# Splitting the query loop of an attention and ternary feed-forward kernel into a projection and a tail, one tile apart

## The chip, the cores and the metric

The kernel runs on all eight cores of one Trainium2 chip, each with its own part of the sequence. The time is device microseconds of the slowest core. The cores don't exchange data.

## What is computed

One transformer layer on x of 4 x 4096 x 1024. A gated linear attention with 8 heads of 128, then a layer norm, then a feed-forward block whose weights are quantized to three values and whose activations are quantized to 8 bits, then a second layer norm. The part that matters here is how the queries are made: a projection, and for each head a division by its length.

```python
def _l2norm(u, eps=1e-12):
    n = jnp.sqrt(jnp.sum(u * u, axis=-1, keepdims=True))
    return u / jnp.maximum(n, eps)
q = _l2norm((x @ Wq).reshape(Bb, Tt, H, DK))
k = _l2norm((x @ Wk).reshape(Bb, Tt, H, DK))
v = (x @ Wv).reshape(Bb, Tt, H, DV)
alpha = jax.nn.sigmoid(x @ Wg).reshape(Bb, Tt, H, DK)
def step(S, qkva):
    q_t, k_t, v_t, a_t = qkva
    S = a_t[..., None] * S + k_t[..., None] * v_t[:, :, None, :]
    return (S, jnp.einsum('bhkv,bhk->bhv', S, q_t))
...
x = _layernorm(x + attention(x) @ Wo)
x = _layernorm(x + bitlinear(gelu(bitlinear(x, w1, b1)), w2, b2))
```

## The kernel before

Each core has 2048 positions of its own and 256 positions ahead of them (the state of the recurrence starts from zero there), so 18 tiles of 128 positions; queries are made for the last 16 of them, tiles 2 to 17. The stages follow each other:

- the load of the value weights and of x, transposed (xres, eight blocks of 128 features);
- the value projection of all 18 tiles (L257 to L267);
- the load of the query weights into the same place, and the query loop (L268 to L319), which the change rewrites;
- for each head: keys, gates and their running sums ("prep", build_prep, L349 to L449), and a scan over 36 chunks of 64 positions (L454 to L582). The prep of the next head is handed out in threes between the chunks of the current one. The prep of head 0 stands alone ahead of the first scan. Between heads two chunks of the feed-forward weights are loaded for their mean absolute value, into the buffers lneg and cuml;
- output projection and first norm, with the quantization of the weights beside it (L629 to L782), loads of 256 KB each followed by two DVE instructions (L654 and L659);
- the feed-forward block, tile by tile (L785 to L925).

Instructions are written out once per engine, and each engine runs its own list in order. The class Prog puts the waits in: every instruction names keys that it reads and writes, and waits for the last writer of what it reads, and for the last writer and all readers of what it writes. A key is only a name: two buffers under one key wait for each other, and one buffer under two keys doesn't.

The query loop, for a tile t, all in the order in which it is written:

- PE: 16 matmuls, two halves of eight, into the PSUM banks ps2 and ps3 (L276). ACT copies each half to SBUF, slot t % 2 of lneg, key qtm0 or qtm1 (L281).
- DVE: eight sums of squares, one per head, into nrm[:, 0:8], key nrmq (L286). ACT: their square root into sct[:, 0:8], key sct (L291). DVE: the clamp (L294) and the reciprocal (L297), also sct.
- DVE and PE, head by head: DVE scales the head into cuml[:, 0:1024], key qhatb (L305), PE transposes it in fp32 (L309) into ps2 (heads 0 to 3) or ps3 (heads 4 to 7), the banks of the projection again. After four heads DVE copies the bank to qstg (L313) and SP stores it to the DRAM tensor qscr, 256 KB (L315).

From qscr each head's prep loads its queries (L436). The key weights and gate weights of a head (POOL, L357 and L362) go to the place of the query weights, so that their load waits for the last query projection. The prep of a head also writes its key lengths into nrm (L409) and, for odd heads, the chunk decays into nrm[:, 8:44] (L418); the reciprocals of the key lengths lie in sct from column 24 on (L415).

In the profile the helpers' lines appear for some operations: L64 is a wait, L115 a DMA issue.

Of the kernel before, what the change touches and what calls it, by code (L numbers as in the profile page):

```python
# [10 lines left out]
AF = mybir.ActivationFunctionType  # L11
ALU = mybir.AluOpType
# [118 lines left out]
def build_program(TW=2048, PFX=512):  # L131
    D = 1024
    H8 = 8
# [6 lines left out]
    NTA = TA // 128  # L140
    NTP = PFX // 128
# [27 lines left out]
    with ExitStack() as ctx:  # L169
# [4 lines left out]
        lneg = e(nc.sbuf_tensor("lneg", [128, 4096], F32))  # L174
        cuml = e(nc.sbuf_tensor("cuml", [128, 4096], F32))
        remz = e(nc.sbuf_tensor("remz", [128, 1024], F32))
        yf32 = e(nc.sbuf_tensor("yf32", [128, 1024], F32))
        u1b = e(nc.sbuf_tensor("u1b", [128, 1024], F32))
        pcf = e(nc.sbuf_tensor("pcf", [128, NCA], F32))
        nrm = e(nc.sbuf_tensor("nrm", [128, 8 + 3 * NTA], F32))  # L180
        sct = e(nc.sbuf_tensor("sct", [128, 64], F32))
# [9 lines left out]
        c_idenf = e(nc.sbuf_tensor("c_idenf", [128, 128], F32))  # L191
# [4 lines left out]
        ps = [e(nc.psum_tensor(f"ps{i}", [128, 512], F32)) for i in range(6)]  # L196
# [4 lines left out]
        P = Prog(nc, ctx)  # L201

        vt = biga[:, 0:NTA * 1024]
        qstg = biga[:, NTA * 1024:NTA * 1024 + 2048].bitcast(F32)
# [52 lines left out]
        for t in range(NTA):  # L257
            for half in range(2):
# [8 lines left out]
                    reads=[f"ps{half}"], writes=["vt"])  # L267
        P.dma("POOL", "wload", WQf.rearrange("p (c n) -> p c n", n=1024),  # L268
              dwq.rearrange("(c p) n -> p c n", p=128),
              ["d_wq"], ["sl_wq", "sl_wv"], k=4)  # L270
        for t in range(NTP, NTA):
            tw = t - NTP
            qslot = t % 2
            qa = lneg[:, qslot * 1024:qslot * 1024 + 1024]
            for half in range(2):
                mq = [(lambda q, c=c, t=t, half=half: q.matmul(  # L276
                    ps[2 + half][:, 0:512], xres[c][:, t * 128:(t + 1) * 128],
                    WQf[:, c * 1024 + half * 512:c * 1024 + half * 512 + 512],
                    start=(c == 0), stop=(c == DC - 1))) for c in range(DC)]
                P.group("PE", mq, reads=XR + ["sl_wq"], writes=[f"ps{2 + half}"])  # L280
                P.emit("ACT", lambda q, qa=qa, half=half: q.activation(  # L281
                    qa[:, half * 512:half * 512 + 512], ps[2 + half][:, 0:512],
                    AF.Copy, bias=0.0, scale=1.0),
                    reads=[f"ps{2 + half}"], writes=[f"qtm{qslot}"])
            for h8 in range(H8):
                P.emit("DVE", lambda q, qa=qa, h8=h8: q.scalar_tensor_tensor(  # L286
                    u1b[:, 0:128], qa[:, h8 * 128:(h8 + 1) * 128], 1.0,
                    qa[:, h8 * 128:(h8 + 1) * 128], ALU.bypass, ALU.mult,
                    accum_out=nrm[:, h8:h8 + 1]),
                    reads=[f"qtm{qslot}"], writes=["u1b", "nrmq"])  # L290
            P.emit("ACT", lambda q: q.activation(  # L291
                sct[:, 0:H8], nrm[:, 0:H8], AF.Sqrt, bias=0.0, scale=1.0),
                reads=["nrmq"], writes=["sct"])
            P.emit("DVE", lambda q: q.tensor_scalar(  # L294
                sct[:, 8:8 + H8], sct[:, 0:H8], 1e-12, None, ALU.max),
                reads=["sct"], writes=["sct"])
            P.emit("DVE", lambda q: q.reciprocal(sct[:, 16:16 + H8], sct[:, 8:8 + H8]),  # L297
                   reads=["sct"], writes=["sct"])
            qb = cuml[:, 0:1024]
            for bb in range(2):  # L300
                pv = ps[2 + bb]
                for k4 in range(4):
                    h8 = bb * 4 + k4
                    qh_t = qb[:, h8 * 128:(h8 + 1) * 128]
                    P.emit("DVE", lambda q, qa=qa, h8=h8, qh_t=qh_t: q.tensor_scalar(  # L305
                        qh_t, qa[:, h8 * 128:(h8 + 1) * 128],
                        sct[:, 16 + h8:17 + h8], None, ALU.mult),
                        reads=[f"qtm{qslot}", "sct"], writes=["qhatb"])
                    P.emit("PE", lambda q, qh_t=qh_t, k4=k4, pv=pv: q.transpose(  # L309
                        pv[:, k4 * 128:(k4 + 1) * 128], qh_t, c_idenf[:]),  # L310
                        reads=["qhatb", "c_idenf"], writes=[f"ps{2 + bb}"])
                qsg = qstg[:, bb * 512:bb * 512 + 512]
                P.emit("DVE", lambda q, pv=pv, qsg=qsg: q.tensor_copy(qsg, pv[:, 0:512]),  # L313
                       reads=[f"ps{2 + bb}"], writes=[f"qstg{bb}"])
                P.dma("SP", "qstore",  # L315
                      d_qscr.rearrange("(h t p) n -> t p h n", h=H8, p=128)
                      [tw, :, bb * 4:bb * 4 + 4, :],
                      qsg.rearrange("p (h n) -> p h n", h=4),
                      [f"qstg{bb}"], ["d_qscr"], k=4)  # L319

        mean_jobs = []
        for wi_, dsrc_ in enumerate((dw1t, dw2t)):
# [26 lines left out]
        def build_prep(h8):  # L349
            par = h8 % 2  # L350
# [4 lines left out]
            pkey = f"pcf{par}"  # L355
# [11 lines left out]
            for s0 in range(0, TA, 512):  # L367
# [11 lines left out]
                                        writes=["ps0"]))  # L379
                E(lambda sl=sl, gw=gw: P.emit("ACT", lambda q: q.activation(  # L380
                    F_k[:, sl], ps[0][:, 0:gw], AF.Copy, bias=0.0, scale=1.0),
                    reads=["ps0"], writes=["kdk"]))
                E(lambda sl=sl, gw=gw: P.emit("ACT", lambda q: q.activation(
                    A_ksq[:, sl], ps[0][:, 0:gw], AF.Square, bias=0.0,
                    scale=1.0), reads=["ps0"], writes=["ksq"]))
                E(lambda mg=mg: P.group("PE", mg, reads=XR + ["wgh"],
                                        writes=["ps1"]))
                E(lambda gw=gw: P.emit("ACT", lambda q: q.activation(
                    remz[:, 0:gw], ps[1][:, 0:gw], AF.Exp, bias=0.0,
                    scale=-1.0), reads=["ps1"], writes=["remz"]))  # L390
                E(lambda gw=gw: P.emit("ACT", lambda q: q.activation(
                    F_lng[:, 0:gw], remz[:, 0:gw], AF.Ln, bias=1.0,
                    scale=1.0), reads=["remz"], writes=["lng"]))
                for cc in range(gw // C):
# [7 lines left out]
                        reads=["lng"], writes=["cuml", "qhat"]))  # L402
# [5 lines left out]
                                      writes=["ps0"]))  # L408
            E(lambda: P.emit("ACT", lambda q: q.activation(  # L409
                nrm[:, 8 + NCA:8 + NCA + NTA], ps[0][:, 0:NTA], AF.Sqrt,  # L410
                bias=0.0, scale=1.0), reads=["ps0"], writes=["nrmk"]))
            E(lambda: P.emit("DVE", lambda q: q.tensor_scalar(
                nrm[:, 8 + NCA:8 + NCA + NTA], nrm[:, 8 + NCA:8 + NCA + NTA],
                1e-12, None, ALU.max), reads=["nrmk"], writes=["nrmk"]))
            E(lambda rks=rks, par=par: P.emit("DVE", lambda q: q.reciprocal(  # L415
                rks, nrm[:, 8 + NCA:8 + NCA + NTA]),
                reads=["nrmk"], writes=[f"rk{par}", "sct"]))
            E(lambda pcf_a=pcf_a, pkey=pkey: P.emit(  # L418
                "ACT", lambda q: q.activation(
                    pcf_a, F_cl[:, C - 1:TA:C], AF.Exp, bias=0.0, scale=-1.0),  # L420
                reads=["cuml"], writes=[pkey]))
            for s0 in range(0, TA, 512):
                sl = slice(s0, min(s0 + 512, TA))
                E(lambda sl=sl: P.emit("ACT", lambda q: q.activation(
# [1 line left out]
                    reads=["cuml"], writes=["e1"]))  # L426
                E(lambda sl=sl: P.emit("ACT", lambda q: q.activation(
                    F_e2[:, sl], F_cl[:, sl], AF.Exp, bias=0.0, scale=1.0),
                    reads=["cuml"], writes=["e2"]))
            for s0 in range(0, TA, 512):  # L430
# [4 lines left out]
                    reads=["kdk", "e2"], writes=[kkey]))  # L435
# [6 lines left out]
            for g in range(max(1, TW // 512)):  # L442
# [6 lines left out]
                    reads=["qhat", "e1"], writes=[qkey]))  # L449
# [4 lines left out]
        for h8 in range(NHD):  # L454
# [3 lines left out]
            rkkey, pkey = f"rk{hpar}", f"pcf{hpar}"  # L458
# [3 lines left out]
                   reads=[], writes=["S0"])  # L462
# [126 lines left out]
        for wi in range(2):  # L589
# [5 lines left out]
            reads=["ps4"], writes=["u1b"])  # L595
        for wi in range(2):
# [8 lines left out]
            reads=["wrow"], writes=["wrow"])  # L605
        for wi in range(2):
# [7 lines left out]
               reads=[], writes=["lneg"])  # L614
# [9 lines left out]
               reads=["ps4"], writes=["scp"])  # L624
        P.emit("DVE", lambda q: q.tensor_copy(scp[:, 20:24], ps[4][:, 12:16]),
               reads=["ps4"], writes=["scp"])
# [44 lines left out]
        for t in range(PT):  # L671
# [10 lines left out]
            for half in range(2):  # L682
                for h8 in range(8):
# [5 lines left out]
                    writes=["ps0", "ps1"])  # L689
            for half in range(2):  # L690
# [3 lines left out]
                    accum_out=sct[:, 16 + half:17 + half]),  # L694
                    reads=[f"ps{half}", "u1b"], writes=["remz", "sct"])
# [287 lines left out]
```

## Time and profile before

| | us |
|---|---|
| time, median of 2 runs | 3600.69 |
| the two runs | 3596.01, 3605.38 |
| time of the profiled execution | 3605.1 |
| its span, from the first to the last instruction of the slowest core, core 6 | 3603.6 |
| spans of the eight cores | 3575.2 to 3603.6 |
| PE busy with matmuls, of the span | 1305.2 (36%) |
| DVE busy | 1491.7 (41%) |
| ACT busy | 774.7 (21%) |
| POOL busy | 210.1 (6%) |

The profile is of one execution, on core 6. Engines: PE is TensorE's matmuls, PEld its weight loads, DVE VectorE, ACT ScalarE, POOL GpSimd, SP SyncE; times in a row are microseconds from the start of the span, unless they are named ns. A row of the timeline is a start, a duration, the engine, the line of the kernel, the operation and what it writes and reads, and in brackets how long the engine was idle before it and what released it. The granted clock (PEclk) is the share of TensorE's full clock of 2.4 GHz that it was given: 1.00 is 2.4 GHz, 0.50 is 1.2 GHz.

### The profile page before, as it was taken

The page shows a single profiled execution, that of the slowest core. Times are in us where ns is not written, and L with a number is a line of the kernel's source. Part 1 is how long each engine was busy: PE and PEld are TensorE (multiplying, and loading weights), DVE is VectorE, ACT ScalarE, POOL GpSimd, SP SyncE. Part 2 cuts the span into 40 slices and gives each one's busy share as a digit, 9 for nine tenths or more (in the row PEclk, how much of TensorE's full clock was granted, in tenths as well). Part 3 has the DMA queues.
Part 4 walks back from the last instruction along what each step waited for, and adds up shares of the span by engine and source line. Part 5 has one row for each costly group of instructions (what it writes and reads, how often), then busy time and mean ns, then how long its engine had stood idle before and what let it go on. Part 6 is the DMA issues. An engine that isn't in the chain of part 4 may idle for free.

```text
span 3603.6 us, 24749 instructions; the slowest of 8 cores (3575.2 to 3603.6 us)
## 1 busy us (share of the span) xinstructions
PE 1305.2 (36%) x5659; PEld 595.1 (17%) x5750; DVE 1491.7 (41%) x3096; ACT 774.7 (21%) x1688; POOL 210.1 (6%) x280
## 2 busy tenths in 40 slices
PE   4544543443444352111111111333333344444442
PEld 2211211221221121000000000111111121212111
DVE  0133323333343333245445444445555444444444
ACT  1100133423333342111100101222222222222221
POOL 0000011101101101011111111000000000000000
PEclk9766665555555555555555555666666666666666
DMA  4210112022112202422222222000000000000000
GB/s 77 35 29 27 32 20 69 18 56 68 29 45 68 69 5 63 111 76 76 78 76 79 81 82 62 12 12 12 12 12 12 12 12 12 12 12 12 15 12 6
DMA packets 120865, 145.13 MB, mean 40 GB/s; under 512 B 73232, under 2 KB 89744, under 8 KB 119568
## 3 DMA queue, kind: packets, MB, share of 16 engines
q0 software_dynamic: 37184, 65.81, 8.0%
q1 hardware_dynamic: 83536, 77.73, 7.5%
q8 instruction: 49, 0.80, 0.1%
q14 instruction: 96, 0.79, 0.1%
HBM read 129.61 MB, written 29.36 MB: 44 GB/s over the span
## 4 chain that ended last, share of the span: by engine, by line
DVE 33%; PE 23%; ACT 15%; DMA 14%; issue 12%; DVEq 1%; POOL 1%; ACTq 0%; SPq 0%; POOLq 0%; another core or an unknown queue 0%
PE ps L888 7%; DMA lneg<-w1t 3%; DMA lneg<-w2t 3%; DVE u1b L804 3%; PE ps L370 2%; PE ps L276 2%; ACT lneg L809 2%; PE ps L374 2%; DVE u1b L866 2%; DVE wsl L870 2%; DVE sct L816 2%; DVE remz L858 2%; ACT remz L820 2%; DVE wsl L862 2%; DMA wsl<-wg 2%
## 5 line engine op out<-in xcount | busy, mean ns | idle before, releaser
L876 PE MATMUL pt<-c_iden,wsl 128*128 128x128 bf16 x512 | 62.2, 308 | 761.2 <-DVE wsl L870 751.8
L888 PE MATMUL ps<-biga,wsl 128*128 128x512 bf16 x992 | 253.9, 421 | 28.3 <-ACT wsl L881 27.4
L798 PE MATMUL ps<-bigb,wsl 128*128 128x512 bf16 x1008 | 233.0, 385 | 53.9 <-DMA wsl<-n1scr 29.2
L552 DVE SCALAR_TENSOR_TENSOR ssb<-ps,ssb 128x128 f32<-128x128 f32 x288 | 84.0, 292 | 405.9 <-ACT ostg L533 354.5
L767 PE MATMUL pt<-c_iden,wsl 128*128 128x128 bf16 x128 | 16.2, 307 | 565.8 <-DVE wsl L764 565.8
L520 PE MATMUL ps<-amsk,biga 64*128 64x64 bf16 x256 | 52.6, 205 | 443.7 <-ACT sbf L515 292.0
L876 PEld LDWEIGHTS pt<-c_iden,wsl 128*128 128x128 bf16 x512 | 50.8, 141 | 776.2 <-issue 776.2
L894 DVE SCALAR_TENSOR_TENSOR remz<-ps,sct,wsl 128x512 f32<-128x512 f32 x32 | 24.0, 751 | 360.2 <-PE ps L888 358.4
L881 ACT ACTIVATE wsl<-pt 128x1024 bf16<-128x1024 bf16 x64 | 65.6, 1024 | 488.4 <-PE pt L876 481.1
L654 DVE TENSOR_SCALAR wsl<-lneg,scp 128x512 bf16<-128x512 f32 x128 | 62.1, 485 | 246.7 <-DMA lneg<-w1t 124.1
L804 DVE SCALAR_TENSOR_TENSOR u1b<-ps,scp,cuml 128x512 f32<-128x512 f32 x128 | 96.0, 750 | 136.8 <-ACT lneg L809 100.6
L489 ACT ACTIVATE khts<-pt,sct 64x128 bf16<-64x128 bf16 x288 | 103.7, 360 | 207.0 <-PE pt L484 146.3
L888 PEld LDWEIGHTS ps<-biga,wsl 128*128 128x128 bf16 x1024 | 108.0, 107 | 170.4 <-issue 78.0
L286 DVE SCALAR_TENSOR_TENSOR u1b<-lneg 128x128 f32<-128x128 f32 x128 | 37.4, 292 | 230.4 <-ACT lneg L281 218.6
L798 PEld LDWEIGHTS ps<-bigb,wsl 128*128 128x128 bf16 x1024 | 97.9, 99 | 186.4 <-issue 89.3
L309 PE MATMUL ps<-c_idenf,cuml 128*128 128x128 f32 x128 | 57.0, 445 | 157.5 <-DVE cuml L305 157.5
L501 DVE SCALAR_TENSOR_TENSOR amsk<-ps,sct,c_tri 64x64 bf16<-64x64 f32 x256 | 71.1, 278 | 98.7 <-PE ps L496 94.9
L816 DVE TENSOR_REDUCE sct<-lneg 128x1 f32<-128x1024 f32 x64 | 78.1, 1220 | 78.8 <-ACT remz L820 64.8
L533 ACT ACTIVATE ostg<-ps 128x64 bf16<-128x64 f32 x256 | 57.3, 224 | 243.2 <-PE ps L526 232.4
L809 ACT ACTIVATE lneg<-u1b 128x512 f32<-128x512 f32 x128 | 80.6, 629 | 123.4 <-DVE u1b L804 123.2
L767 PEld LDWEIGHTS pt<-c_iden,wsl 128*128 128x128 bf16 x128 | 12.4, 138 | 573.2 <-issue 573.2
L696 ACT ACTIVATE u1b<-remz 128x1024 f32<-128x1024 f32 x16 | 16.9, 1056 | 417.5 <-DVE remz L691 417.5
(160 smaller groups left out, 2918.4 us busy)
## 6 DMA issues: line engine op xcount, KB each, us to landing
lneg<-w1t POOLq DMA_DIRECT2D x64, 256.0 KB, 3.1
lneg<-w2t POOLq DMA_DIRECT2D x64, 256.0 KB, 3.0
qscr<-biga SPq DMA_DIRECT2D x32, 256.0 KB, 2.3
lneg<-w1t SPq DMA_DIRECT2D x4, 2048.0 KB, 10.6
cuml<-w1t SPq DMA_DIRECT2D x4, 2048.0 KB, 16.5
lneg<-w2t SPq DMA_DIRECT2D x4, 2048.0 KB, 10.7
cuml<-w2t SPq DMA_DIRECT2D x4, 2048.0 KB, 15.8
u1b<-xtm SPq DMA_DIRECT2D x16, 512.0 KB, 3.6
```

Source lines behind the costliest of these rows:

```text
L276: mq = [(lambda q, c=c, t=t, half=half: q.matmul(ps[2 + half][:, 0:512], xres[c][:, t * 128:(t + 1) * 128], WQf[:, c * 1024 + half * 512:c ...
L370: mk = [(lambda q, c=c, s0=s0, gw=gw: q.matmul(ps[0][:, 0:gw], WKh[:, c * 128:(c + 1) * 128], xres[c][:, s0:s0 + gw], start=(c == 0), stop ...
L374: mg = [(lambda q, c=c, s0=s0, gw=gw: q.matmul(ps[1][:, 0:gw], WGh[:, c * 128:(c + 1) * 128], xres[c][:, s0:s0 + gw], start=(c == 0), stop ...
L489: q.activation(khts[row0:row0 + 64, 0:128], psK[row0:row0 + 64, 0:128], AF.Copy, bias=0.0, scale=rk_c),
L552: q.scalar_tensor_tensor(ssb[:, nxt * 128:nxt * 128 + 128], psO[:, 64:192], 1.0, ssb[:, cur * 128:cur * 128 + 128], ALU.bypass, ALU.add),
L798: mms = [(lambda q, c=c, s=s, bank=bank, n1a=n1a: q.matmul(ps[bank][:, 0:512], n1a[:, c * 128:(c + 1) * 128], t1q[:, c * 4096 + s * 512:c ...
L804: P.emit("DVE", lambda q, bank=bank, s=s, t=t: q.scalar_tensor_tensor(u1b[:, (s % 2) * 512:(s % 2) * 512 + 512], ps[bank][:, 0:512], scp[: ...
L809: P.emit("ACT", lambda q, s=s: q.activation(lneg[:, s * 512:(s + 1) * 512], u1b[:, (s % 2) * 512:(s % 2) * 512 + 512], AF.Gelu, bias=0.0, ...
L816: P.emit("DVE", lambda q, qsl=qsl, qq=qq: q.tensor_reduce(sct[:, 36 + qq:37 + qq], lneg[:, qsl], AX.X, ALU.max, apply_absolute_value=True) ...
L820: P.emit("ACT", lambda q, qsl=qsl, qq=qq: q.activation(remz[:], lneg[:, qsl], AF.Square, bias=0.0, scale=1.0, accum_out=sct[:, 60 + qq:61 ...
L876: trs = [(lambda q, cb=bb * 8 + kk, kk=kk, pv=pv: q.transpose(pv[:, kk * 128:(kk + 1) * 128], N2TM[:, cb * 128:(cb + 1) * 128], c_iden[:]) ...
L888: mms.append(lambda q, c2=c2, half=half: q.matmul(ps[4 + half][:, 0:512], N2F[:, c2 * 128:(c2 + 1) * 128], t2q[:, c2 * 1024 + half * 512:c ...
```

## The change

The loop body becomes two functions. q_proj(t) holds the projection with ACT's two copies; q_tail(t) holds all the rest, from the squares to the stores. The loop writes q_proj of the first tile ahead, and then for each tile q_proj of the next one and q_tail of its own, so that on PE and ACT the projection of tile t + 1 stands ahead of the tail of tile t.

So that two tiles can be under way, nrm, sct and the scaled heads in cuml get two slots, each with a key of its own (nrmq0 and nrmq1, sct0 and sct1, qhatb0 and qhatb1); inside one tile the eight heads share one key, as before. The transposes go to the banks ps0 and ps1, which the value projection used, and no longer to the projection's own. The second slot of nrm overlaps the chunk decays of odd heads, and the second slot of sct the reciprocals of the key lengths, so three instructions of the prep name the keys as well. Number, size and kind of all instructions stay as they are.

```diff
-        for t in range(NTP, NTA):
-            tw = t - NTP
+        def q_proj(t):
             qslot = t % 2
             qa = lneg[:, qslot * 1024:qslot * 1024 + 1024]
             ...
+        def q_tail(t):
+            tw = t - NTP
+            qslot = t % 2
+            qa = lneg[:, qslot * 1024:qslot * 1024 + 1024]
+            sc0 = qslot * 24
+            nr0 = qslot * 8
+            sk, nk = f"sct{qslot}", f"nrmq{qslot}"
             for h8 in range(H8):
             ...
-                    accum_out=nrm[:, h8:h8 + 1]),
-                    reads=[f"qtm{qslot}"], writes=["u1b", "nrmq"])
+                    accum_out=nrm[:, nr0 + h8:nr0 + h8 + 1]),
+                    reads=[f"qtm{qslot}"], writes=["u1b", nk])
             P.emit("ACT", lambda q: q.activation(
-                sct[:, 0:H8], nrm[:, 0:H8], AF.Sqrt, bias=0.0, scale=1.0),
-                reads=["nrmq"], writes=["sct"])
+                sct[:, sc0:sc0 + H8], nrm[:, nr0:nr0 + H8], AF.Sqrt,
+                bias=0.0, scale=1.0), reads=[nk], writes=[sk])
             ...
-            qb = cuml[:, 0:1024]
+            qb = cuml[:, qslot * 1024:qslot * 1024 + 1024]
             for bb in range(2):
-                pv = ps[2 + bb]
+                pv = ps[bb]
             ...
-                        reads=[f"qtm{qslot}", "sct"], writes=["qhatb"])
+                           reads=[f"qtm{qslot}", sk],
+                           writes=[f"qhatb{qslot}"])
                     P.emit("PE", lambda q, qh_t=qh_t, k4=k4, pv=pv: q.transpose(
                         pv[:, k4 * 128:(k4 + 1) * 128], qh_t, c_idenf[:]),
-                        reads=["qhatb", "c_idenf"], writes=[f"ps{2 + bb}"])
+                        reads=[f"qhatb{qslot}", "c_idenf"], writes=[f"ps{bb}"])
             ...
+        q_proj(NTP)
+        for t in range(NTP, NTA):
+            if t + 1 < NTA:
+                q_proj(t + 1)
+            q_tail(t)
             ...
                 nrm[:, 8 + NCA:8 + NCA + NTA], ps[0][:, 0:NTA], AF.Sqrt,
-                bias=0.0, scale=1.0), reads=["ps0"], writes=["nrmk"]))
+                bias=0.0, scale=1.0), reads=["ps0"],
+                writes=["nrmk", "nrmq1"]))
             ...
-                reads=["nrmk"], writes=[f"rk{par}", "sct"]))
+                reads=["nrmk"], writes=[f"rk{par}", "sct0", "sct1"]))
             ...
-                reads=["cuml"], writes=[pkey]))
+                reads=["cuml"], writes=[pkey, "nrmq1"]))
```

## Rows read from the trace of the kernel before

**Rows 1.** The page's first line: the span of the slowest core and of all.

```profile
span 3603.6 us, 24749 instructions; the slowest of 8 cores (3575.2 to 3603.6 us)
```

**Rows 2.** Stretches: length, busy us of PE, PEld, DVE, ACT, POOL, granted clock, DMA.

```profile
132.00:434.00 302.00, 143.31 (x378) 55.55 (x387) 101.56 (x448) 22.45 (x48) 1.76 (x2) 0.64 0.11 29
151.50:157.40 5.90, 5.51 (x17) 2.03 (x17) 0.69 (x1) 0.89 (x2) 0.00 (x0) 0.70 0.18 47
157.40:162.30 4.90, 0.00 (x0) 0.00 (x0) 3.06 (x19) 0.52 (x2) 0.00 (x0) 0.96 0.00 0
162.30:170.30 8.00, 3.53 (x9) 1.62 (x10) 2.60 (x8) 0.00 (x0) 0.00 (x0) 0.50 0.11 33
```

**Rows 3.** Waits of 132 to 434 us: us in total, times, longest.

```profile
DVE u1b L286 <- ACT lneg L281: 218.6, 16, 137.8
...
DVE cuml L305 <- PE ps L309: 67.4, 96, 0.7
ACT sct L291 <- DVE u1b L286: 53.9, 16, 3.7
...
PE ps L276 <- DVE biga L313: 0.2, 1, 0.2
```

**Rows 4.** Timeline of the second tile of the query loop, all engines.

```profile
151.73 1.49 PE L276 MATMUL ps<-wsl 128*128 128x512 bf16 x3
...
157.11 0.60 ACT L281 ACTIVATE lneg<-ps 128x512 f32<-128x512 f32 x1 [1.13 <-PE ps L276]
157.81 0.29 DVE L286 SCALAR_TENSOR_TENSOR u1b<-lneg 128x128 f32<-128x128 f32 x1 [5.08 <-ACT lneg L281]
...
161.04 0.21 ACT L291 ACTIVATE sct<-nrm 128x8 f32<-128x8 f32 x1 [3.33 <-DVE u1b L286]
...
161.94 0.29 DVE L305 TENSOR_SCALAR cuml<-lneg,sct 128x128 f32<-128x128 f32 x1
...
170.12 1.48 PE L276 MATMUL ps<-wsl 128*128 128x512 bf16 x3
170.43 0.69 DVE L313 COPY biga<-ps 128x512 f32<-128x512 f32 x1 [0.70 <-PE ps L309]
...
176.53 0.60 ACT L281 ACTIVATE lneg<-ps 128x512 f32<-128x512 f32 x1 [2.10 <-PE ps L276]
```

**Rows 5.** Timeline of ACT in the query loop: first copy and root, last root.

```profile
138.71 0.60 ACT L281 ACTIVATE lneg<-ps 128x512 f32<-128x512 f32 x1 [2.37 <-PE ps L276]
142.65 0.21 ACT L291 ACTIVATE sct<-nrm 128x8 f32<-128x8 f32 x1 [3.34 <-DVE u1b L286]
...
424.08 0.21 ACT L291 ACTIVATE sct<-nrm 128x8 f32<-128x8 f32 x1 [3.33 <-DVE u1b L286]
```

**Rows 6.** Timeline of ACT in head 0's prep: two instructions in a row.

```profile
436.88 0.60 ACT L380 ACTIVATE bigb<-ps 128x512 f32<-128x512 f32 x1 [12.59 <-PE ps L370]
...
437.37 0.59 ACT L383 ACTIVATE bigb<-ps 128x512 bf16<-128x512 f32 x1
```

**Rows 7.** Timeline of ACT in the value projection: two halves in a row.

```profile
60.92 0.60 ACT L264 ACTIVATE biga<-ps 128x512 bf16<-128x512 f32 x1 [1.13 <-PE ps L259]
...
62.65 0.60 ACT L264 ACTIVATE biga<-ps 128x512 bf16<-128x512 f32 x1 [1.13 <-PE ps L259]
```

**Rows 8.** Timeline at the loop's end: key weights' issue, first key projection.

```profile
420.62 0.88 POOL L115 DMA_DIRECT2D wsl<-wk  x1 [305.35 <-PE ps L276]
...
433.16 1.49 PE L370 MATMUL ps<-wsl 128*128 128x512 bf16 x3
```

**Rows 9.** The page's DMA issues: count, KB each, us to landing.

```profile
qscr<-biga SPq DMA_DIRECT2D x32, 256.0 KB, 2.3
```

**Rows 10.** The bf16 transposes of the feed-forward block: ns min/median/max, first and last start.

```profile
L876 PE MATMUL pt<-c_iden,wsl x512: 263/311/314, 2286.1 to 3568.4; 128*128 128x128 bf16 x171
```

**Rows 11.** What L654's engine waited for: us, times.

```profile
  DMA lneg<-w1t: 124.1, 56
  DMA lneg<-w2t: 122.4, 53
```

## What the change should do, on record before its time was known

> **What bounds the kernel now.** I read the page first: no engine is busy for half the span and the span belongs to the slowest of eight cores, 3603.6 us [rows 1]. So a chain of waits sets the time, stage by stage, and the change has to be priced in the stage that it touches. The table of stretches gives that stage: the query loop fills 132 to 434 us on core 6, 302 us, with PE busy 143, DVE 102 and ACT 22 us [rows 2]. Nobody is the bound there; the engines take turns. The waits of that stretch say how [rows 3]: DVE's square sums (L286) wait for ACT's copy of the projection (L281), 16 times; ACT's square root (L291) waits for the square sums, 53.9/16 = 3.4 us each; DVE's scalings (L305) wait for PE's transposes, 67.4/96 = 0.70 us each.
>
> The timeline of one tile gives the lengths [rows 4]. I call T the moment when PE starts a projection (first L276), B the start of ACT's second copy (L281), S the start of the square root (L291). For the tile that begins at T = 151.73: B = 157.11, first square sum 157.81, S = 161.04, first scaling 161.94, and the next tile's T is 170.12. PE takes up the next projection at once, because it has only been waiting for the last transpose. So a tile is three pieces in a row:
> - T to B, the projection: 5.38 us here, 6.41 us for the next tile (170.12 to 176.53);
> - B to S, the copy and the eight square sums: 3.93 us, a fixed length of DVE and ACT work;
> - S to the next T, root, clamp, reciprocal and the chain of scaling and transposing eight heads: 9.08 us.
> Over the stage S goes from 142.65 to 424.08 in 15 steps [rows 5], 18.76 us each, so the mean projection is 18.76 - 3.93 - 9.08 = 5.75 us. It swings between the two lengths because its first matmuls run at a granted clock of 0.50 (1.2 GHz) and the rest at 1.00 (2.4 GHz), and the moment of the rise varies [rows 2].
>
> **The change part by part.** *Order on PE and ACT.* The projection of tile t+1 now stands ahead of the tail of tile t on both engines. PE: projection t+1 follows the last transpose of tile t-1, as a projection does now, so T to B stays 5.75 us; its banks ps2 and ps3 were emptied by the two copies of tile t, a whole tail earlier. ACT works in order, so the root of tile t queues behind the two copies of tile t+1. It can start when the second of them is through: between 0.49 us after B (distance of two ACT instructions that don't wait for each other, 436.88 and 437.37 [rows 6]) and 0.61 us (the copy's full 0.60 us). I take 0.55.
>
> *Square sums.* DVE's eight pairs of L286 are not fewer, but the tile that they read has been in SBUF for a whole tail. DVE starts them after the previous tile's last copy L313, which starts 0.31 us after T and takes 0.69 us (170.43 against 170.12 [rows 4]); from first square sum to root is 161.04 - 157.81 = 3.23 us. They end near T + 1.00 + 3.23 = T + 4.23, while the root must wait until T + 5.75 + 0.55 = T + 6.30. They are hidden with 2.1 us to spare, and with 1.7 us on a short projection of 5.38. Without that cover they would cost their 3.2 us again.
>
> *What is late next* is therefore PE's projection itself, and behind it the unchanged chain S to T. The chain does not shorten: the key of the scaled heads is now one per slot, qhatb0 or qhatb1, but within a tile all eight heads share one, so each scaling still waits for the transpose before it, those 0.70 us. Only the first head of a tile is freed of the previous tile, and it never waited (S to L305 is 0.90 us of root, clamp and reciprocal). Moving the transposes from ps2/ps3 to ps0/ps1 frees the projection from L313, a wait that the stretch has once, for 0.2 us [rows 3]. Both at 0.
>
> *Period.* Before 5.75 + 3.93 + 9.08 = 18.76 us; after 5.75 + 0.55 + 9.08 = 15.38 us; 3.38 us less for each tile in the steady part.
>
> *Ends of the loop.* First tile: projection 3 follows projection 2 on PE with the clock already up. At that clock 16 matmuls take two halves of 1.73 us (62.65 - 60.92, the value stage [rows 7]), 3.46 us. Projection 2 ends just ahead of its second copy at 138.71 [rows 5], so projection 3 ends near 142.1, and with its copy the root of tile 2 starts near 142.7, where it starts now (142.65). So the next T stays at 151.73, but projection 3 is already done. From there 14 projections (tiles 4 to 17) each with the tail of the tile before it: 14 x 15.38 = 215.3 us. Last tile: nothing is left to project, its square sums stand in the open, root at T + 4.23, next T at T + 4.23 + 9.08 = 13.3 us. End: 151.73 + 215.3 + 13.3 = 380.3, against 433.16 now, where PE starts the key projection of head 0 (L370) [rows 8]. **Gain 52.8 us.**
>
> *Queues that the move passes.* SP: the 32 stores of qscr are issued as before, two per tile, 2.3 us to landing each [rows 9], and tiles still follow each other at 15 us; the next on SP is the load of head 0's queries, long after. POOL: the key weights' load waits for the last projection (L276), issued at 420.62 while PE is free for it only at 433.16 [rows 8]; after the change the last projection ends a tail and a half ahead of PE's need, so the cover grows from 12.5 us to about 23 us. Cost 0; were it gone, at most those 12.5 us.
>
> *Added waits.* The new key nrmq1 on L410 and L419 makes ACT wait for DVE's and its own old instructions, eight heads. Lower end 0; upper end, one root's length of 0.21 us for each of 16 instructions, 3 us. Behind them on ACT stand the copies of the head that runs. I take 0, as what they wait for lies a head back or just ahead in ACT's own order.
>
> **The sum.** The profiled execution took 3605.1 us for its span of 3603.6; 3605.1 - 52.8 = 3552.3. It lies 4.4 us above the median of the runs, 3600.69, so the median should be 3600.7 - 52.8 = **3548 us**, 1.5% less. A measurement of this kernel tells 2%, 72 us, from no change; this forecast is inside that.
>
> **The rivals.** *The clock stays up.* After a projection PE now idles from B to the first transpose some 2 us instead of 5.3. In the rows the clock stayed high while PE idled from 157.4 to 162.3 (granted 0.96) and was down to 0.50 through the transposes [rows 2]. So the first transposes of a tile will start at the high clock; if they held it, every projection would take 3.46 us and about 0.1 to its copy, the bound would pass to DVE's square sums (T + 4.23), and each fp32 transpose would shorten in the ratio of the short to the middle duration of the bf16 ones, 263/311 [rows 10], 444 to 375 ns, 0.55 us per tile. Period 4.23 + 9.08 - 0.55 = 12.8 us; 14 x 2.6 = 36 us more: 3511 us, faster by over 2%. For it: the shorter gap. Against it: 8 us of transposes at 44% PE busy (3.53 of 8.00) stood at 0.50 throughout, and one tile still contains them. Chance 0.05.
> The Trainium skill (TensorE: Matmul & The Clock Gate, "Why this matters for your kernels") asks for short idle gaps between bursts of matmuls so that the clock stays, which would make this rival's 3511; the same page (Part 4, PE-mode transpose) says that transposes do not count as activity for the clock, which would leave the sum at 3548. The rows of the transposes at 0.50 agree with the second.
>
> *Given back.* The tail of the loop or head 0 waits for something that the 53 us covered: the key and gate weights (up to 12.5 us), the first projection pair at the low clock (another 3.4 us), all projections long. Together, 25 us with the 9 of long projections, they leave 28 us of gain, 3573, and one of them alone some 3560; nearly nothing left would need the square sums uncovered, 15 x 3.2 = 48 us, 3596. Against it: the slack above. Chance 0.09 (of it 0.03 above 3570).
>
> *Slower.* After attention each core quantizes the weights, and DVE waits there for their loads, 124.1 and 122.4 us [rows 11]. All eight cores load there at about the same time; if the shift lined them up more closely and the loads took 21% longer, 53/246.5, the gain is gone; from there it is a loss, and at 51% longer, 125/246.5, a loss of 72 us, 3673. Against it: every core runs the same loop and shifts by about the same, so their order to each other stays (spans 3575.2 to 3603.6 now [rows 1]). Chance 0.03 for slower than 3601.
>
> **How the numbers follow.** The forecast has 0.83. Its own bounds: all projections short or all long, 14 x (5.75 - 5.38) = 5 less or 14 x (6.41 - 5.75) = 9 more; ACT's 0.55 between 0.49 and 0.61, 1 us; two early transposes per tile at the high clock, 2 x 0.07 x 15 = 2 us less; nrmq1 up to 3 us more; and the two runs of the kernel lie 9 us apart. That is 3548 - 17 = 3531 (5, 1, 2 and 9) to 3548 + 22 = 3570 (9, 1, 3 and 9). Left out: the clock rival, the upper part of the second, the slower one, and some 0.03 of plain scatter, 0.14. Faster by over 2% (below 3529): 0.06, the clock rival and a little scatter. Slower by over 2%: 0.02. Within 2%: 0.92.
>
> **What would show it.** In the changed profile the steps of S should be about 15.4 us apart and the query loop should end near 380 us; L286 should be released by L313's end, not by ACT's copy, and ACT's root should wait 0 for DVE; L305's 0.70 us behind each transpose must still be there; PE's gap from projection to first transpose about 2 us. Wrong would be: a step near 12.8 us with the transposes under 400 ns (clock rival), a step near 18.8 (square sums not covered), L370 waiting for its weights, or a later stage, above all L654's wait for its loads, that is longer by what the loop gained.

## The result, and the profile after

| | us |
|---|---|
| before, median of 8 runs (3590.12 to 3605.38) | 3594.93 |
| after, median of 9 runs (3515.89 to 3539.23) | 3531.66 |
| ratio after to before, with 95% interval | 0.9817 (0.9799 to 0.9835) |
| profiled execution before, after | 3605.1, 3531.66 |

By the ratio the change is worth 66 us of 3595 (59 to 72), by the two medians 63: the sign and the place were as forecast, the size was not, 53 us. The ratio puts the changed kernel at 3529 us, under the range's lower end of 3531 and 19 us under the forecast of 3548; the interval reaches across the 2% that the chances were cut at. Of the 19 us, 6 are the kernel before itself, whose median is 3594.93 over eight runs where the forecast started from 3600.69, 9 are the query stage, and 4 lie outside it, within the interval. As a gain, 66 us lies inside the 31 to 70 us that the range of 3531 to 3570 meant from 3600.69.

The measure for all that follows is the query stage: from the first query projection on PE to the first key projection of head 0. Averaged over the eight cores it took 300.2 us before (299.2 to 301.3) and 238.4 after (237.2 to 239.6), **61.8 us less, and 60 to 63 on every core**. For core 0 of the changed kernel, the slowest, the two ends are the first starts in these rows of the lines L275 (L276 before) and L388 (L370 before); the columns are min/median/max ns, then first and last start:

```profile
L275 PE MATMUL ps<-wsl x92: 379/631/634, 130.6 to 345.6; 128*128 128x512 bf16 x92
...
L388 PE MATMUL ps<-wsl x106: 269/631/634, 369.9 to 1251.3; 128*128 128x512 bf16 x82, 128*128 128x256 bf16 x24
```

The whole stage, then three stretches in one tile's tail (length, busy us of PE, PEld, DVE, ACT, POOL, granted clock, DMA), to set against [rows 2]:

```profile
130.60:369.90 239.30, 132.84 (x377) 53.01 (x386) 100.05 (x447) 20.77 (x48) 1.75 (x2) 0.69 0.14 37
...
155.40:157.20 1.80, 0.00 (x0) 0.00 (x0) 0.66 (x3) 0.69 (x2) 0.00 (x0) 1.00 0.00 0
157.20:160.20 3.00, 1.20 (x4) 0.56 (x4) 0.86 (x3) 0.00 (x0) 0.00 (x0) 1.00 0.00 0
160.20:164.30 4.10, 1.39 (x4) 0.63 (x4) 1.75 (x5) 0.00 (x0) 0.00 (x0) 0.51 0.21 64
```

DVE is as busy as before (100 us against 102) and PE is busy 10 us less (133 against 143), so nearly all of the 62 us is time in which DVE stood idle. PE's idle stretch in this tile is now 1.8 us long and the clock is still at 1.00 when the first four transposes run; only the last four find it at 0.51. In [rows 2] all eight stood at 0.50. Four is the most that any tile of this kernel shows: over all tiles and cores it is 40 of 128, 2.5 per tile.

The timeline of that tile answers [rows 4] (start, duration, engine, line, what it did, idle time before it and who ended that):

```profile
150.40 0.69 DVE L324 COPY biga<-ps 128x512 f32<-128x512 f32 x1 [0.70 <-PE ps L320]
151.01 0.28 DVE L293 SCALAR_TENSOR_TENSOR u1b<-lneg 128x128 f32<-128x128 f32 x1
...
153.83 0.29 DVE L293 SCALAR_TENSOR_TENSOR u1b<-lneg 128x128 f32<-128x128 f32 x1
...
155.49 0.60 ACT L280 ACTIVATE lneg<-ps 128x512 f32<-128x512 f32 x1 [1.13 <-PE ps L275]
155.98 0.20 ACT L298 ACTIVATE sct<-nrm 128x8 f32<-128x8 f32 x1
156.28 0.17 DVE L301 TENSOR_SCALAR sct<-sct 128x8 f32<-128x8 f32 x1 [2.16 <-ACT sct L298]
...
157.30 0.30 PE L320 MATMUL ps<-c_idenf,cuml 128*128 128x128 f32 x1 [1.91 <-DVE cuml L314]
157.71 0.29 DVE L314 TENSOR_SCALAR cuml<-lneg,sct 128x128 f32<-128x128 f32 x1 [0.56 <-PE ps L320]
...
161.27 0.45 PE L320 MATMUL ps<-c_idenf,cuml 128*128 128x128 f32 x1 [1.14 <-DVE cuml L314]
161.83 0.29 DVE L314 TENSOR_SCALAR cuml<-lneg,sct 128x128 f32<-128x128 f32 x1 [0.70 <-PE ps L320]
```

Three things are to be seen. The square sums (L293) start straight behind DVE's copy L324, with no wait, and the last one, started at 153.83, is done 1.9 us ahead of the root at 155.98: they are hidden. The root stands 0.49 us behind the second copy and shows no wait of its own; DVE now waits for it, 2.16 us. And a transpose takes 0.30 us at the high clock and 0.45 at the low one, which takes the wait of the next scaling from 0.70 to 0.56 us.

The step from root to root, to set against [rows 5], is (347.62 - 141.14) / 14 = 14.75 us on this core and 14.73 over all cores, where it was 18.76 and 15.38 had been forecast:

```profile
141.14 0.20 ACT L298 ACTIVATE sct<-nrm 128x8 f32<-128x8 f32 x1
...
347.62 0.20 ACT L298 ACTIVATE sct<-nrm 128x8 f32<-128x8 f32 x1
360.77 0.21 ACT L298 ACTIVATE sct<-nrm 128x8 f32<-128x8 f32 x1 [12.96 <-DVE u1b L293]
```

The waits of the stage against [rows 3] (us in total, times, longest): the square sums wait for ACT once, at the start, no longer 16 times, and the scalings' wait is shorter by 5 us.

```profile
DVE u1b L293 <- ACT lneg L280: 136.3, 1, 136.3
...
DVE cuml L314 <- PE ps L320: 62.5, 96, 0.7
```

### The profile page after: what moved, and what is told of

Read it like the earlier page. It is cut to its first block, busy times and chain, and to the rows that moved or that the text cites. A ratio compares the mean times of both kernels' runs of the same rounds, so it can differ in the third digit from the quotient of the medians.

```text
span 3530.1 us, 24738 instructions; the slowest of 8 cores (3503.6 to 3530.1 us)
## 1 busy us (share of the span) xinstructions
PE 1290.0 (37%) x5659; PEld 590.8 (17%) x5750; DVE 1490.5 (42%) x3096; ACT 772.7 (22%) x1688; POOL 209.2 (6%) x280
## 4 chain that ended last, share of the span: by engine, by line
DVE 33%; PE 23%; ACT 15%; DMA 14%; issue 12%; DVEq 1%; POOL 1%; ACTq 0%; SPq 0%; POOLq 0%
PE ps L907 7%; DMA lneg<-w1t 3%; DMA lneg<-w2t 3%; DVE u1b L823 3%; PE ps L388 2%; PE ps L275 2%; ACT lneg L828 2%; DVE u1b L885 2%; DVE wsl L889 2%; DVE sct L835 2%; DVE remz L877 2%; PE ps L392 2%; ACT remz L839 2%; DVE wsl L881 2%; ACT wsl L900 2%
## 5 line engine op out<-in xcount | busy, mean ns | idle before, releaser
L539 PEld LDWEIGHTS ps<-amsk,biga 64*128 64x128 bf16 x256 | 25.5, 100 | 480.4 <-issue 480.4
L534 ACT ACTIVATE sbf<-ssb 128x128 bf16<-128x128 f32 x256 | 78.7, 307 | 105.7 <-DVE ssb L580 103.8
## 6 DMA issues: line engine op xcount, KB each, us to landing
cuml<-w2t SPq DMA_DIRECT2D x4, 2048.0 KB, 13.3
```

What stands on the lines that cost most here:

```text
L534: P.emit("ACT", lambda q, cur=cur: q.activation(sbf[:], ssb[:, cur * 128:cur * 128 + 128], AF.Copy, bias=0.0, scale=1.0), reads=[f"S{cur}" ...
L539: lambda q, psO=psO, row0=row0, v_c=s["v_c"]: q.matmul(psO[:, 0:64], v_c, amsk[row0:row0 + 64, 0:64], start=True, stop=False),
```

## The experiments

All of them are compared by the query stage, which is alike on all cores within 3 us in every kernel but the last. "Late" counts what follows the stage, to the end of the span, mean of the cores.

| kernel | query stage | against before | late | time, median |
|---|---|---|---|---|
| before | 300.2 | | 3156 | 3594.93 |
| the change | 238.4 | -61.8 | 3146 | 3531.66 |
| e1, old order with new slots and banks | 301.0 | +0.8 | 3160 | 3608.84 (one run) |
| e2, new order with old banks | 237.9 | -62.3 | 3144 | 3524.86 (one run) |
| e3, square sums twice | 268.6 | -31.6 | 3145 | 3549.95 (one run) |
| e4, a filler behind each transpose | 231.1 | -69.1 | 3163 | 3539.90 (one run) |
| e7, old kernel with a key per head | 219.3 | -80.9 | 3148 | 3505.27 (one run) |
| e6, the change with a key per head | 156.6 | -143.6 | 3146 | 3443.62 |
| e8, e6 with the copies last | 128.9 (124.0 on cores 4 to 7) | -171.3 (-176.2) | 3145 | 3406.62 |

**Which part of the change acts: e1 and e2.** e1 takes back the order alone:

```diff
-        q_proj(NTP)
         for t in range(NTP, NTA):
-            if t + 1 < NTA:
-                q_proj(t + 1)
+            q_proj(t)
             q_tail(t)
```

> The changed kernel with the old order: each tile's projection is written directly ahead of its own tail; the slots, the keys and the move of the transposes to ps0 and ps1 stay. Measure: the query stage, from the first query projection to the first key projection, mean over the eight cores: 300.2 us in the kernel before, 238.4 in the changed one. Order theory (all of the gain comes from the projection of the next tile standing ahead of the tail): 300 us, no gain, time about 3595. Bank theory (part of the gain comes from the transposes leaving the projection's banks): less than 300, by as much as the move is worth; I would read 297 or less as such a part.

Measured: 301.0 us, nothing gained. The square sums wait for ACT 16 times again, and every transpose is back at the low clock (columns of the second row: busy us, mean ns, idle before and its releaser):

```profile
DVE u1b L293 <- ACT lneg L280: 217.5, 16, 136.2
```

```profile
L320 PE MATMUL ps<-c_idenf,cuml 128*128 128x128 f32 x128 | 57.2, 447 | 157.5 <-DVE cuml L314 157.5
```

e2 keeps the order and puts the transposes back into the projection's banks:

```diff
-                pv = ps[bb]
+                pv = ps[2 + bb]
...
-                        reads=[f"qhatb{qslot}", "c_idenf"], writes=[f"ps{bb}"])
+                        reads=[f"qhatb{qslot}", "c_idenf"], writes=[f"ps{2 + bb}"])
...
-                    reads=[f"ps{bb}"], writes=[f"qstg{bb}"])
+                    reads=[f"ps{2 + bb}"], writes=[f"qstg{bb}"])
```

> The changed kernel with the transposes put back into ps2 and ps3, the projection's banks; the new order and the slots stay. Order theory: 238 us of query stage as in the changed kernel, time about 3530, because DVE's copy out of the bank ends 1 us after the projection's start, ahead of its second half. Bank theory: the second half of a projection waits for that copy and the stage is longer, up to 300 us.

Measured: 237.9 us. The move to other banks is worth nothing here; the bank theory falls in both runs, and the order carries all 62 us. The slots and keys that two tiles under way need stay in e1 and e2 alike; by themselves they gain nothing (e1).

**Are the square sums covered, and by how much: e3.**

```diff
-            for h8 in range(H8):
+            for h8 in [*range(H8), *range(H8)]:
                 P.emit("DVE", lambda q, qa=qa, h8=h8: q.scalar_tensor_tensor(
```

> The changed kernel with the eight square sums of each tile done twice, into the same columns. Cover theory (the sums are hidden behind the projection up to the slack that the profile shows): the root can start at about T + 1.00 + 6.46 = T + 7.5 where it starts now at about T + 6.0, so 1.4 us per tile for 14 tiles and 3.2 for the last, 23 us, and up to 9 us more if the longer gap on PE lets the clock fall ahead of the transposes: query stage 260 to 272 us. If the sums are not hidden at all (rival): 16 x 3.23 = 52 us more, 290 us. If they were far off the path: 0 to 3 us.

Measured: 268.6 us, 30.2 more than the change, within what the cover theory gave, and far from both 52 and 3. Part of that agreement is luck. In the steady part a step takes 16.40 instead of 14.73 us, 1.67 more where 1.4 was expected, 23.4 us for 14 steps; the last tile takes 3.4 us more; and the first tile, whose sums stand in the open as well and which the expectation forgot, takes another 3.3 us (13.22 from the first projection to its root instead of 9.89). The doubled sums now reach past the projection, and the root waits for DVE in every tile:

```profile
ACT sct L298 <- DVE u1b L293: 35.4, 16, 16.6
```

The run also bears on the clock. With a longer gap ahead of the transposes fewer of them ran at the high clock. From the mean of L320, 426 ns here and 399 in the change, between 299 at the high and 444 at the low clock, it is (444 - 426) / 145 x 128 = 16 of 128 transposes, against 40 in the change and none in e1:

```profile
L320 PE MATMUL ps<-c_idenf,cuml 128*128 128x128 f32 x128 | 54.5, 426 | 128.8 <-DVE cuml L314 128.8
```

```profile
L320 PE MATMUL ps<-c_idenf,cuml 128*128 128x128 f32 x128 | 51.1, 399 | 105.2 <-DVE cuml L314 105.2
```

The first row is e3, the second the change. (Counted in the timelines of all cores the means are 17 and 40.)

**Can the clock be held: e4.** A matmul that nobody reads behind every transpose:

```diff
                         reads=[f"qhatb{qslot}", "c_idenf"], writes=[f"ps{bb}"])
+                    P.emit("PE", lambda q: q.matmul(
+                        ps[4][:, 0:512], c_iden[:], vt[:, 0:512],
+                        start=True, stop=True),
+                        reads=["vt", "c_iden"], writes=["ps4"])
```

> The changed kernel with one more matmul after each transpose in the query loop: 128x512 bf16 of the identity and the values, into ps4, read by nobody. It does no useful work. Clock theory (what was gained beyond the forecast of 53 us is the clock still being high when the first transposes start; a busier PE keeps it there): all transposes take 0.30 us where 0.44 is the low clock's, projections 3.5 us, the square sums become the bound, period 4.25 + 7.9 = 12.2 us, query stage about 200 us, time about 3495. Rival (the transposes' length does not come from the clock, or the clock does not answer to this): transposes stay at 0.44, each projection starts up to 0.43 us later behind the last filler, stage 238 to 246 us.

Measured: 231.1 us, 7 less than the change, neither 200 nor the rival's 238 to 246. The transposes do shorten with the clock, but the filler did not keep it up: in one tile the granted clock is 0.93 over the first three transposes and their fillers and 0.50 over the other five.

```profile
156.00:158.60 2.60, 1.55 (x6) 0.49 (x7) 0.86 (x3) 0.00 (x0) 0.00 (x0) 0.93 0.00 0
158.60:163.80 5.20, 4.12 (x10) 1.18 (x11) 1.83 (x6) 0.00 (x0) 0.00 (x0) 0.50 0.18 50
```

Over all cores 58 of 128 transposes ran at the high clock instead of 40, and the distance from a tile's last transpose to the second copy of the next projection fell from 5.77 to 5.39 us. What would hold the clock through the tail was not found this way; in e6 below, where the tail itself is shorter, 98 of 128 transposes ran at the high clock.

**What is late next: e6, e7, e8.** The prediction named the chain of scalings and transposes, held by one key for eight heads that lie in separate columns. e6 gives each head its own key on top of the change, e7 does the same in the kernel before (the edit of e6):

```diff
-                           writes=[f"qhatb{qslot}"])
+                           writes=[f"qhatb{qslot}_{h8}"])
...
-                        reads=[f"qhatb{qslot}", "c_idenf"], writes=[f"ps{bb}"])
+                        reads=[f"qhatb{qslot}_{h8}", "c_idenf"], writes=[f"ps{bb}"])
```

> The changed kernel with a key of its own for each of the eight scaled heads of a slot, so that DVE's scaling of a head no longer waits for the transpose of the head before it. Nothing else changes. Chain theory (what is late next is the chain of scalings and transposes, held by the shared key): from the root to the last transpose 8.5 us now; without the waits 0.9 for clamp and reciprocal, four scalings at about 0.3, 0.4 to the bank's last transpose, 0.6 of copy, four scalings and 0.4 again, about 4.6 us; 3.9 us less for each of 16 tiles, query stage 238 - 62 = 176 us, time about 3467. Rival (DVE's or PE's own work sets the chain, or the projection does): less than 10 us gained.

> The kernel before, with its old order, banks and single slots, and a key of its own for each of the eight scaled heads. Chain theory: the waits between scaling and transpose cost the same in the old order, so 16 x 3.9 = 62 us less: query stage 300 - 62 = 238 us, time about 3532, as much as the whole change. If the keys help only where the projection already stands ahead (rival): 300 us.

Measured: e6 156.6 us of stage and 0.9589 of the time before (0.9573 to 0.9605); e7 219.3 us. The keys take 81.8 us off the change and 80.9 off the kernel before: the two edits add up, and the keys are the larger one. The timeline of e6:

```profile
206.13 0.21 ACT L298 ACTIVATE sct<-nrm 128x8 f32<-128x8 f32 x1
...
207.02 0.87 DVE L314 TENSOR_SCALAR cuml<-lneg,sct 128x128 f32<-128x128 f32 x4
...
207.46 0.89 PE L320 MATMUL ps<-c_idenf,cuml 128*128 128x128 f32 x4 [1.98 <-DVE cuml L314]
208.45 0.69 DVE L324 COPY biga<-ps 128x512 f32<-128x512 f32 x1 [0.55 <-PE ps L320]
209.06 0.86 DVE L314 TENSOR_SCALAR cuml<-lneg,sct 128x128 f32<-128x128 f32 x4
...
210.36 1.49 PE L275 MATMUL ps<-wsl 128*128 128x512 bf16 x3
```

Four scalings take 0.87 us together, with no wait between them, and from the root to the next projection it is 210.36 - 206.13 = 4.2 us, where it was 9.08 in the kernel before. Over all cores the distance from the root to a tile's last transpose fell from 8.91 to 4.23 us in e7 and from 8.52 to 4.00 in e6, 75 and 72 us for 16 tiles, where I had put 62. The rest, 6 and 10 us, lies in the projection: the distance from a tile's last transpose to the second copy of the next projection fell from 5.88 to 5.47 us in e7 (15 times) and from 5.77 to 5.09 in e6 (14 times). The clock was granted at 0.84 on average over e6's stage, where the kernel before has 0.64 [rows 2] and the change 0.69:

```profile
130.00:287.00 157.00, 103.23 (x378) 47.98 (x387) 91.53 (x448) 20.84 (x48) 1.76 (x2) 0.84 0.21 56
```

e8 lets DVE scale all eight heads before it copies the two banks:

```diff
...
+            for bb in range(2):
+                pv = ps[bb]
                 qsg = qstg[:, bb * 512:bb * 512 + 512]
                 P.emit("DVE", lambda q, pv=pv, qsg=qsg: q.tensor_copy(
```

> As the kernel with a key for each head, and DVE scales all eight heads of a tile before it copies the two banks out of PSUM. Chain theory: the first copy (0.6 us until the next DVE instruction) and the wait for the fourth transpose leave the chain from the root to the last transpose, about 1 us per tile: about 3.6 us of chain, query stage 160 us, time about 3451. The copies then stand ahead of the next tile's square sums, which end at about T + 5, still ahead of the projection's end at T + 5.3. If DVE becomes the bound (rival): the root waits for the square sums and the stage stays at 170 to 176 us.

Measured: 128.9 us and 0.9511 of the time before (0.9469 to 0.9553), 3406.62 us, **the fastest of these kernels and ahead of both the kernel before and the change**. Its stage is 134 us on cores 0 to 3 and 124 us on cores 4 to 7 of the profiled run, which at 3437.79 us is the longest of its four (the others 3404 to 3408). The two groups differ in the granted clock, 0.82 over the stage on core 2 and 0.91 on core 4, so I read e8 by the 124 us; the first row is core 2, the second core 4:

```profile
141.90:274.40 132.50, 97.30 (x376) 45.94 (x385) 89.49 (x447) 20.89 (x48) 1.76 (x2) 0.82 0.25 64
```

```profile
128.30:253.20 124.90, 89.58 (x376) 44.10 (x385) 89.28 (x447) 20.97 (x48) 1.75 (x2) 0.91 0.27 68
```

On core 4 the root starts at 177.22, the last of eight transposes is done three microseconds later, and the next projection starts at 180.06:

```profile
177.22 0.20 ACT L298 ACTIVATE sct<-nrm 128x8 f32<-128x8 f32 x1
...
178.10 1.66 DVE L314 TENSOR_SCALAR cuml<-lneg,sct 128x128 f32<-128x128 f32 x8
...
178.53 1.69 PE L320 MATMUL ps<-c_idenf,cuml 128*128 128x128 f32 x8 [1.91 <-DVE cuml L314]
...
180.06 0.81 PE L275 MATMUL ps<-wsl 128*128 128x512 bf16 x3
```

The direction was right each time; the size was short by 19 us (e6, e7) and by 36 (e8, against 124), for two reasons. The chain shortened by more than was put on it, 13 us of the 19 in e7 and 10 in e6. And the expectations held the projection's length fixed, while it fell in both, the other 6 and 10 us, with a granted clock of 0.75 over the stage in e7 against 0.64 before and 0.84 in e6 against 0.69; in e8 it fell further, from 5.09 to 4.16 us on cores 4 to 7.

## Why the prediction was right or wrong, point by point

**The order, and the square sums hidden: right.** They run with no wait and end 1.9 us ahead of the root where 2.1 had been worked out, e1 shows that without the new order there is no gain, and e3 that the slack is about what the profile said: doubling sums of 3.2 us cost 1.67 us a step, 3.2 - 1.9 = 1.3 of uncovered sums and 0.3 in the tail and the projection (root to last transpose 8.72 instead of 8.52 us, from there to the second copy of the next projection 5.87 instead of 5.77).

**ACT's root behind the second copy, 0.55 us: right,** 0.49 us, the lower of the two bounds.

**The two zeros, banks and the shared key: right.** e2 puts the banks at nothing. The shared key still held every scaling behind a transpose.

**The ends of the loop: right.** The root of the first tile comes 10.5 us after the first projection (141.14 - 130.6, core 0) where 142.65 - 132.07 = 10.58 was to be kept, and the last tile's root 13.15 us after the one before it, against 13.3 for the length of that piece. The wait for the key weights costs nothing: L388 starts at 369.88, 0.24 us behind the start of the last transpose, 369.64.

**The chain from root to the next projection, "9.08 us, unchanged": wrong, and this is the step that failed.** It contains eight transposes, and I took their length from a profile in which all of them ran at the low clock, min/median/max 444/444/448 ns. The prediction saw that the first ones of a tile would start at the high clock, but left it out of the sum and put it into the bounds as 2 per tile x 0.07 us x 15 = 2 us. It was 2.5 per tile and 0.145 us each (299 against 444 ns), 40 x 0.145 = 5.8 us, and the distance from the root to the last transpose fell by as much, 0.39 us a tile. The number was about right; the price was half. In e2, with the old banks, it was 42 of 128, so the clock shortened them and not the move to other banks.

The price came from the bf16 transposes, "263/311" [rows 10], and that was a misreading: the two lengths aren't two clocks. In the kernel before, the first transpose of a burst has 263 ns and the next ones 311, all at a granted 0.50 (core 6). At a granted 1.00 the same line has 216 to 219 ns (core 2), and 218/311 = 0.70 is nearly the fp32 ratio, 299/444 = 0.67. The same trace had the right price, 0.13 us with 0.70, in a stage that I didn't look at by clock. First the two of core 6, then the two of core 2:

```profile
L876 PE MATMUL pt<-c_iden,wsl x16: 263/311/311, 2286.1 to 2287.6; 128*128 128x128 bf16 x16
...
2286.00:2287.70 1.70, 1.64 (x16) 1.63 (x16) 0.00 (x0) 0.53 (x1) 0.00 (x0) 0.50 0.00 0
```

```profile
L876 PE MATMUL pt<-c_iden,wsl x8: 216/218/219, 2360.5 to 2360.8; 128*128 128x128 bf16 x8
...
2360.40:2361.10 0.70, 0.61 (x8) 0.46 (x8) 0.00 (x0) 0.64 (x1) 0.00 (x0) 1.00 0.00 0
```

**The projection, 5.75 us: right in kind, a little long.** Over all cores the distance from a tile's last transpose to the second copy of the next projection went from 5.88 to 5.77 us, the distance from the root to the last transpose from 8.91 to 8.52, and from the copy to the root it is 0.49 instead of 0.55. Together 0.11 + 0.39 + 0.06 = 0.56 of the 0.65 us by which the step is shorter than forecast (15.38 to 14.73); the rest is mostly that one tile and one core stood for all (from the second copy to the root it was 3.96 us over all cores before, not 3.93). And 14 x 0.65 = 9.1 us is what the stage lacked: 52.8 + 9.1 = 61.9, measured 61.8.

**The rival "the clock stays up": a part of it happened.** The clock was up for 40 of 128 transposes and fell in every tile, so it was worth 6 to 9 us and not 36. I had cut it into all or nothing. Its own rows showed the clock at a granted 0.96 while PE idled for 4.90 us [rows 2], and its text said that the first transposes would start at the high clock; the sum should have carried that as a term with a length, not only as a chance.

The Trainium skill (TensorE: Matmul & The Clock Gate, Part 4, PE-mode transpose) says that transposes don't count as activity for the clock as matmuls do. The prediction found its rows of transposes at 0.50 in agreement. The clock does fall during the transposes here, at about 160.2 us above, but it fell in e4 as well, with a matmul of 512 columns behind each, and in another stage of the kernel before the trace disagrees with the page. On core 2 PE idled for 47 us and then ran nothing but transposes; 24 of them ran at a granted 0.50, and the clock had risen to 1.00 when the next eight ran (the rows of core 2 above). Cores 0, 5 and 7 show the same once each. So transposes alone, close together, did not keep the clock from rising; why it falls during the sparser ones of the query loop stays open.

```profile
2357.02 1.86 PE L876 MATMUL pt<-c_iden,wsl 128*128 128x128 bf16 x16 [47.29 <-DVE wsl L870]
2359.29 1.01 PE L876 MATMUL pt<-c_iden,wsl 128*128 128x128 bf16 x8 [0.41 <-ACT wsl L881]
2360.46 0.61 PE L876 MATMUL pt<-c_iden,wsl 128*128 128x128 bf16 x8 [0.16 <-ACT wsl L881]
...
2357.00:2359.90 2.90, 2.47 (x23) 2.25 (x24) 0.00 (x0) 1.63 (x2) 0.00 (x0) 0.50 0.00 0
```

**The added waits of nrmq1, 0: not tested.** No run takes them out. What follows the stage is no longer in the change than before (3146 against 3156 us), and their upper bound of 3 us is less than that part's scatter.

**"Given back" and "slower": didn't happen.** What follows the stage took 3146 us instead of 3156 in the two profiles. I don't count those 10 us to the change: over the nine kernels this late part lies between 3144 and 3163 us without following the order (e7, old order, 3148; e4, new order, 3163), most of it in the heads' scan, 984 to 998 us. Within one execution the cores differ by more: 3146 to 3170 us in the kernel before. Why it moves was not settled. It makes up most of the difference between the 73 us by which the two profiled executions lie apart and the stage's 62; that the runs lie 66 us apart is within the interval, 59 to 72 us, which holds the 62.

## What to carry to other kernels

When work is moved so that an engine idles less, price again what that engine does next: here, with a gap of about 2 us in the place of 5.3, a third of the transposes ran at the high clock, and that was 6 of the 9 us that the sum lacked. Before you take two lengths of an operation as its prices at two clocks, look up the granted clock at which each of them ran: the shorter one may only have been the first of a burst. And read what a shared key serializes before the order of whole stages is rebuilt: eight heads in separate columns under one name cost 81 us, more than the 62 us that the new order gave, and the edit was two strings. Last, compare the gain with the gain and not only time with time: 6 of the 19 us between forecast and result came from a starting median of two runs.

## What the runs showed of the hardware

- An fp32 transpose of 128x128 takes 299 ns at a granted clock of 1.00 and 444 ns at 0.50, a ratio of 0.67; the bf16 ones of the same size take 218 and 311 ns, 0.70, and the first of a burst 263 ns at 0.50.
- After 47 us of idling and 24 bf16 transposes at 0.50, and no other matmul, the clock stood at 1.00 for the next eight (kernel before, core 2).
- A matmul of 512 columns behind each transpose did not keep the clock up in e4: it was down to 0.50 after the third transpose in the tile shown.
- DVE scalings of 128x128 in fp32, 0.29 us long each, come 0.20 us apart when none waits (eight in 1.66 us in e8); ACT's copy of 128x512, 0.60 us long, lets the root start 0.49 us after its own start.
